# Output projection of a linear-attention block: eight float32 products a pair replaced by three float32r passes, with the result transposed afterwards

**Profiler page.** The page is one execution under the profiler, slowest core; times in us unless marked ns, Lnnn a source line. Parts: engine busy times, 40 slices in busy tenths (PEclk is TensorE's granted clock), DMA queues, the critical chain, the costliest instruction groups (busy, mean ns, idle before and its releaser), DMA issues.

```text
span 553.8 us, 19519 instructions
## 1 busy us (share of the span) xinstructions
PE 519.7 (94%) x8545; PEld 448.9 (81%) x8545; DVE 399.9 (72%) x1100; ACT 295.1 (53%) x577; POOL 74.3 (13%) x113
## 2 busy tenths in 40 slices
PE   3889799999999999999999999999999999999995
PEld 2677678977899788997889888898889987898894
DVE  5688776777687776778687776877768685667654
ACT  3556555556545565554754555545654547555341
POOL 4102002010220111201130101301112010101022
PEclk9999999999999999999999999999999999999999
DMA  6100000000000000000000000000000000000001
GB/s 199 33 3 22 2 2 3 21 2 3 1 22 2 2 21 1 23 2 22 1 2 21 4 21 1 11 12 3 21 2 2 3 11 13 1 2 4 21 1 39
DMA packets 12004, 8.13 MB, mean 15 GB/s; under 512 B 1552, under 2 KB 11408, under 8 KB 11920
## 3 DMA queue, kind: packets, MB, share of 16 engines
q1 hardware_dynamic: 7392, 4.79, 3.1%
q10 hardware_dynamic: 4528, 2.10, 1.4%
HBM read 4.79 MB, written 2.10 MB: 12 GB/s over the span
## 4 chain that ended last, share of the span: by engine, by line
PE 76%; DVE 13%; ACT 5%; issue 4%; POOL 1%; DMA 0%; SPq 0%; ACTq 0%; DVEq 0%; POOLq 0%
PE avs L605 10%; PE mx L396 9%; PE pr_q L438 7%; PE sc L571 7%; PE pr_k L438 6%; PE ks L529 5%; PE sc L438 4%; PE pr_k L536 4%; PE mx L421 4%; PE avs L588 4%; PE avs L438 4%; DVE probs L1019 3%; DVE kT L1003 2%; PE ks L553 2%; DVE state L1013 2%
## 5 line engine op out<-in xcount | busy, mean ns | idle before, releaser
L1019 DVE TENSOR_TENSOR probs<-sc,causal 128x512 f32<-128x512 f32 x128 | 82.1, 683 | 8.9 <-PE sc L571 8.8
L1003 DVE SCALAR_TENSOR_TENSOR kT<-e_k,r_k 128x512 f32<-128x512 f32 x64 | 44.1, 689 | 43.7 <-ACT r_k L833 43.7
L605 PE MATMUL avs<-v_aug,probs 128*64 128x65 f32 x2048 | 73.8, 225 | 0.0
L1003 DVE SCALAR_TENSOR_TENSOR qT<-e_q,r_q 128x512 f32<-128x512 f32 x64 | 44.0, 687 | 36.5 <-ACT r_q L840 36.2
L605 PEld LDWEIGHTS avs<-v_aug,probs 128*64 128x64 f32 x2048 | 64.9, 138 | 4.4
L839 ACT ACTIVATE e_q<-pr_q 128x512 f32<-128x512 f32 x64 | 38.4, 600 | 42.0 <-PE pr_q L438 42.0
L571 PE MATMUL sc<-qT,kT 64*64 64x128 f32 (+1 forms) x2048 | 59.3, 253 | 0.0
L396 PE MATMUL mx<-wo_sb,oT 128*128 128x128 f32 x448 | 59.2, 275 | 0.0
L857 ACT ACTIVATE state<-ks 128x65 f32<-128x65 f32 x64 | 14.5, 227 | 82.7 <-PE ks L553 82.6
L571 PEld LDWEIGHTS sc<-qT,kT 64*64 64x64 f32 x2048 | 48.7, 133 | 9.8 <-issue 6.3
L396 PEld LDWEIGHTS mx<-wo_sb,oT 128*128 128x128 f32 x448 | 55.0, 192 | 0.6
(11 more groups left out here) (193 smaller groups left out, 1037.8 us busy)
## 6 DMA issues: line engine op xcount, KB each, us to landing
x_in<-in_L_attn_x ACTq DMA_DIRECT2D x15, 64.0 KB, 2.3
x_in<-in_L_attn_x ACTq DMA_DIRECT2D x7, 128.0 KB
out<-x SPq DMA_DIRECT2D x7, 128.0 KB, 1.8
out<-x SPq DMA_DIRECT2D x14, 64.0 KB, 2.1
w_raw<-in_L_attn_Wv SPq DMA_DIRECT2D x1, 512.0 KB, 4.3
w_raw<-in_L_attn_Wk SPq DMA_DIRECT2D x1, 512.0 KB, 4.9
w_raw<-in_L_attn_Wq SPq DMA_DIRECT2D x1, 512.0 KB, 5.7
wo_sb<-in_L_attn_Wo SPq DMA_DIRECT2D x1, 512.0 KB, 7.0
```

What stands on the lines that cost most here:

```text
L605: last = pe.matmul(av_rows[r, e, c, 0:HEAD + 1], probs[:, p % 2, e, c, r], v_aug[:, c, p, e, 0:HEAD + 1], start=False, stop=(c == NC - 1), ...
L1003: dve.scalar_tensor_tensor(to[:, p % 3, :], e[:], 1.0, r[:], ALU.min, ALU.add).then_inc(phi_set, 1)
L1019: dve.tensor_tensor(probs[:, p % 2, e, :, :].rearrange("p (m n) t -> p m n t", n=2), sc[e][:].rearrange("p (m n t) -> p m n t", n=2, t=P), ...
```

**Timings so far.**

| what | value |
|---|---|
| time, median of 3 runs | 554.85 us (554.37 to 555.12) |
| profiled execution: time, span | 555.49 us, 553.8 us |
| TensorE matmuls (PE) busy | 519.7 us, 94% |
| VectorE (DVE) busy | 399.9 us, 72% |
| ScalarE (ACT) busy | 295.1 us, 53% |
| GpSimd (POOL) busy | 74.3 us, 13% |
| chain that ended last | PE 76%, DVE 13%, ACT 5%, issue 4%, POOL 1% |
| granted TensorE clock | 1.0 over the span |

**Computes.**

```python
_ln = layernorm
def attn(x, Wq, Wk, Wv, Wo):
    Q, K, V = phi(x @ Wq), phi(x @ Wk), x @ Wv          # phi(a) = elu(a) + 1
    S, z = cumsum(K outer V), cumsum(K)                  # causal, over the tokens
    out = (Q . S) / max(Q . z, 1e-6)                     # 16 heads of 64
    return out @ Wo                                      # 1024 -> 128
x1 = x + 0.5 * (_ln(x) @ sign(w).T)
u  = _ln(x1)
y1 = u + attn(_ln(u, g1, b1), Wq, Wk, Wv, Wo)
x2 = x1 + y1 + gelu(_ln(y1, g2, b2) @ Wf1) @ Wf2
out = x2 + 0.5 * (_ln(x2) @ sign(w).T)
```

**Patch.** The output projection of a pair is made with Wo as the stationary operand and the transposed output as the moving one: three float32r passes (high by high, low weights by high, high weights by low) over 512 columns. The result comes out transposed, so ScalarE copies it to `yT`, and TensorE turns it in four transposes (`turn_y`, a new use of `mx`) before VectorE adds it. ScalarE evicts each `turn_out` twice, to `oT_hi` in float32r and to `oT` in float32 (now two buffers); GpSimd makes the low part `oT_lo`, 128x512, for each pair. The even pairs' passes stand ahead of `turn_out`, not behind it; pairs 6 and 7 are both made in slot 4, and slot 5 has `turn_y`. Wo is split once, in turn 0, by ScalarE and VectorE. `x1_all` and `y0_all` become rings of four batches. The tail after the last turn follows suit.

```diff
-BACK = ["wo"]
+BACK = ["wo", "wo_T"]
...
-        x1_all = sb("x1_all", [P, B, T])
-        y0_all = sb("y0_all", [P, B, T])
+        x1_all = sb("x1_all", [P, KEPT, T])
+        y0_all = sb("y0_all", [P, KEPT, T])
...
-        oT = sb("oT", [P, NP, T])
+        oT = sb("oT", [P, 2, T])
+        oT_hi = sb("oT_hi", [P, NP, T], F32R)
+        oT_lo = sb("oT_lo", [P, NP, T], F32R)
+        yT = sb("yT", [P, T])
...  GpSimd
+            def low_out(b, p):
+                pool.wait_ge(oT_set, b * NP + p + 1)
+                pool.tensor_tensor(oT_lo[:, p, :], oT[:, p % 2, :], oT_hi[:, p, :].bitcast(F32), ALU.subtract) \
+                    .then_inc(oT_lo_set, 1)
...
+                for p in range(NP):
+                    if p == 0 and late is not None:
+                        inverse_root("ffn2", late + 1)
+                    if p == ffn1_slot(turn) and a is not None:
+                        second_inverse_root(a + 2)
+                        inverse_root("in", a + 2)
+                    if p == 5 and c is not None:
+                        inverse_root("ln2", c + 1)
+                    if p >= 2:
+                        low_out(b, p - 2)
...  TensorE
-                pe.wait_ge(oT_set, turn.back * NP + p + 1)
-                for c in range(NC):
-                    last = pe.matmul(mx[:, c * P:(c + 1) * P], oT[:, p, c * P:(c + 1) * P], wo_sb[:, p, :],
-                                     start=(p == 0 and c == 0), stop=(p == NP - 1), skip_group_check=True)
+                pe.wait_ge(oT_lo_set, turn.back * NP + p + 1)
+                last = out_passes(mx, p)
                 if p == NP - 1:
                     last.then_inc(mx_filled, 1)
+
+            def out_passes(to, p):
+
+                pe.matmul(to[:], wo_hi[:, p, :], oT_hi[:, p, :], start=(p == 0), stop=False)
+                pe.matmul(to[:], wo_lo[:, p, :], oT_hi[:, p, :], start=False, stop=False)
+                return pe.matmul(to[:], wo_hi[:, p, :], oT_lo[:, p, :], start=False, stop=(p == NP - 1))
+
+            def turn_y(turn):
+
+                mx_free(turn, "wo_T")
+                for c in range(NC):
+                    last = pe.transpose(mx[:, c * P:(c + 1) * P], yT[:, c * P:(c + 1) * P], ident[:])
+                last.then_inc(mx_filled, 1)
...  slot_a
-                elif 2 <= p <= 5 and turn.back is not None:
+                elif 2 <= p <= 4 and turn.back is not None:
                     out_projection(turn, 2 * p - 3)
+                elif p == 5 and turn.back is not None:
+                    turn_y(turn)
...
+            def slot_of_passes(turn, p):
+
+                if 1 <= p <= 4 and turn.back is not None:
+                    out_projection(turn, 2 * p - 2)
+                if p == 4 and turn.back is not None:
+                    out_projection(turn, 7)
...  slot_b
-                elif 1 <= p <= 4 and turn.back is not None:
-                    out_projection(turn, 2 * p - 2)
...  iteration
                         project_k(b, p + 2)
+                    slot_of_passes(turn, p)
                     if p >= 2:
                         turn_out(b, p - 2)
                     slot_b(turn, p)
...  ScalarE
                 act.wait_ge(out_turned, b * NP + (p + 1))
-                act.activation(oT[:, p, :], ks[:], ACT.Copy).then_inc(oT_set, 1)
+                act.activation(oT_hi[:, p, :], ks[:], ACT.Copy)
+                if b * NP + p >= 2:
+                    act.wait_ge(oT_lo_set, b * NP + p - 1)
+                act.activation(oT[:, p % 2, :], ks[:], ACT.Copy).then_inc(oT_set, 1)
...
+                    if p == 4 and turn.back is not None:
+                        copy_from_mx(turn, "wo", yT)
+                    if p == 3 and b == 0:
+                        act.activation(wo_hi[:], wo_raw[:], ACT.Copy).then_inc(wo_hi_set, 1)
...  VectorE
-                dve.wait_ge(mx_filled, turn.mx("wo"))
+                dve.wait_ge(mx_filled, turn.mx("wo_T"))
...
+                        dve.wait_ge(wo_hi_set, 1)
+                        dve.tensor_tensor(wo_lo[:], wo_raw[:], wo_hi[:].bitcast(F32), ALU.subtract) \
+                            .then_inc(wo_lo_set, 1)
...  tail, TensorE
-            for f in range(NF):
-                late_up(f)
+            late_up(0)
+            late_up(1)
+            for g in range(2):
+                pe.wait_ge(tail_yT_set, g + 1)
+                for c in range(NH):
+                    t = slice((g * NH + c) * P, (g * NH + c + 1) * P)
+                    last = pe.transpose((pr_q, pr_k)[g][:, c * P:(c + 1) * P], yT[:, t], ident[:])
+                last.then_inc(tail_yT_turned, 1)
+            late_up(2)
+            late_up(3)
```

More of the change, by code:

```diff
@@ L32 @@
 LARGEST = float(np.finfo(np.float32).max)
-USES_OF_MX = ["mlp_T", "gelu0", "gelu1", "gelu2", "gelu3", "wf2", "ffn1_T", "ffn1", "wo", "ffn2_T", "xn_T", "ffn2"]
+USES_OF_MX = ["mlp_T", "gelu0", "gelu1", "gelu2", "gelu3", "wf2", "ffn1_T", "ffn1", "wo", "wo_T", "ffn2_T", "xn_T", "ffn2"]
 FRONT = ["ffn1_T", "ffn1", "xn_T"]
-BACK = ["wo"]
+BACK = ["wo", "wo_T"]
 class Turn:
@@ L73, in macaron_kernel @@
     NH = NC // 2
+    KEPT = 4
     HALF = [slice(g * NH * P, (g + 1) * NH * P) for g in range(2)]
@@ L101, in macaron_kernel @@
         w_lo = sb("w_lo", [P, 3, HD], F32R)
-        wo_sb = sb("wo_sb", [P, NP, D])
+        wo_raw = sb("wo_raw", [P, NP, D])
+        wo_hi = sb("wo_hi", [P, NP, D], F32R)
+        wo_lo = sb("wo_lo", [P, NP, D], F32R)
         wf1_hi = sb("wf1_hi", [P, F], F32R)
@@ L226, in macaron_kernel @@
         oT_set = sem("oT_set")
+        oT_lo_set = sem("oT_lo_set")
+        wo_hi_set, wo_lo_set = sem("wo_hi_set"), sem("wo_lo_set")
+        tail_oT_lo_set, tail_yT_set, tail_yT_turned = sem("tail_oT_lo_set"), sem("tail_yT_set"), sem("tail_yT_turned")
+        tail_oT_hi_set = sem("tail_oT_hi_set")
         x3_stored = sem("x3_stored")
@@ L251, in _ @@
                 sp.dma_start(gb[:, i:i + 1], v.rearrange("(d o) -> d o", o=1)).then_inc(gb_loaded, 16)
-            sp.dma_start(wo_sb[:], Wo.rearrange("(q p) n -> p q n", p=P)).then_inc(back_w_loaded, 16)
+            sp.dma_start(wo_raw[:], Wo.rearrange("(q p) n -> p q n", p=P)).then_inc(back_w_loaded, 16)
             sp.dma_start(wf1_raw, Wf1).then_inc(back_w_loaded, 16)
@@ L320, in residual_sum @@
                     pool.wait_ge(x3_stored, c * 48)
-                pool.wait_ge(mx_drained, turns[c + 1].mx("wo"))
-                pool.tensor_tensor(x2[:], y1[:], x1_all[:, c, :], ALU.add).then_inc(sum_set, 1)
+                pool.wait_ge(mx_drained, turns[c + 1].mx("wo_T"))
+                pool.tensor_tensor(x2[:], y1[:], x1_all[:, c % KEPT, :], ALU.add).then_inc(sum_set, 1)
+            def low_out(b, p):
+                pool.wait_ge(oT_set, b * NP + p + 1)
+                pool.tensor_tensor(oT_lo[:, p, :], oT[:, p % 2, :], oT_hi[:, p, :].bitcast(F32), ALU.subtract) \
+                    .then_inc(oT_lo_set, 1)
             def iteration(turn):
-                a, c, late = turn.front, turn.back, turn.late
-                if a is not None:
+                b, a, c, late = turn.attn, turn.front, turn.back, turn.late
+                if b > 0:
+                    low_out(b - 1, NP - 2)
+                if a is not None and b > 0:
                     inverse_root("ffn1", a + 2)
+                if b > 0:
+                    low_out(b - 1, NP - 1)
                 if late is not None:
                     residual_sum(turn)
[L331 to L336, removed]
+                if a is not None and b == 0:
+                    inverse_root("ffn1", a + 2)
+                for p in range(NP):
[8 more added lines that the diff above has]
+                        low_out(b, p - 2)
             def chunks(g):
@@ L348, in _ @@
                 iteration(turn)
+            low_out(B - 1, NP - 2)
             residual_sum(tail)
@@ L354, in _ @@
                 pool.wait_ge(tail_y_set, g + 1)
-                pool.tensor_tensor(tail_x[:, HALF[g]], tail_y[:, HALF[g]], x1_all[:, B - 1, HALF[g]], ALU.add) \
+                pool.tensor_tensor(tail_x[:, HALF[g]], tail_y[:, HALF[g]], x1_all[:, (B - 1) % KEPT, HALF[g]], ALU.add) \
                     .then_inc(sum_set, 1)
@@ L686, in _ @@
             pe.wait_ge(wf1_lo_set, 1)
+            pe.wait_ge(wo_lo_set, 1)
             for turn in turns[1:]:
@@ L693, in tail_out_projection @@
                     pe.wait_ge(oT_set, (B - 1) * NP + p + 1)
[L694 to L702, removed]
+                if p < NP - 1:
+                    pe.wait_ge(oT_lo_set, (B - 1) * NP + p + 1)
+                else:
+                    pe.wait_ge(tail_oT_hi_set, 2)
+                    pe.wait_ge(tail_oT_lo_set, 2)
+                last = out_passes(pr_k, p)
+                if p == NP - 1:
+                    last.then_inc(tail_wo_filled, 1)
             def late_up(f):
@@ L947, in _ @@
                 act.wait_ge(tail_out_turned, g + 1)
-                act.activation(oT[:, NP - 1, HALF[g]], (ks[:], av[0])[g][:, 0:NH * P], ACT.Copy) \
```

(34 more changed lines are left out.)

**Outcome.** Slower: a run takes 2.8% more time than it did.

The changed kernel takes 570.38 us (570.0 to 572.68) against 554.85 us for the kernel before, four executions each: a ratio of 1.028, 95% interval 1.0257 to 1.0304. The range of the prediction ended at 562.

What follows compares the result with a forecast made beforehand. TensorE was taken to bound slots holding the output projection, a loop through three engines the short ones. 554.85 - 1 (turns 1 to 7) + 3 (turn 0) + 0.5 (tail) gave about 557 us, range 550 to 562.

Steps and rivals of the forecast that it cites:

- TensorE bounds the full slots, and a loop over ScalarE and VectorE the short ones: Slots with the output projection are TensorE-bound; short slots follow the transpose-to-states loop, 5.55 us inside a distance of 6.70.
- the 0.3 more that was forecast: Slot 6, where TensorE already waited 0.94 us for states: it waits some 0.3 us longer.
- a wait of 0.6: Slot 5, its passes gone: about 5.4 us of slot against a loop of some 6.05, a wait of 0.6 us.
- The price of the products: Output projection: a pair falls from eight records, 0.90 us, to three passes, 0.69; seven turns give 11.8 us back.
- Slots 3 and 4 still cover the loop with passes: Slots 3 and 4: passes still cover the loop, lengthened by the second eviction to some 6.05 us.
- eats the rest: Turns 1 to 7: passes moved ahead of the transposes eat the rest of the 1.2 us a turn.
- Turns 1 to 7: Turns with a projection: about even, say -1 us together, the loop taking back TensorE's gain of 8.6 us.
- Turn 0, +3 us: Turn 0, no projection to shrink: four slots at the loop cost 2 us, splitting Wo 1.
- splitting Wo: Turn 0: splitting Wo costs 1 us.
- The tail, +0.5 us: Tail: shorter passes traded for a longer eviction chain, +0.5 us.

**Why the prediction was wrong.**

Forecast were 557 us, 2.2 more than before; measured were 570.4, 15.5 more. The main cause: ScalarE's second eviction of the transposed output makes VectorE's keys 0.5 us later, GpSimd's subtraction beside them another 0.2, and the even pairs' passes, moved ahead of the transposes of output rows, no longer stand between these and the transposes of the keys, so TensorE gets there 0.8 us earlier and waits. With the passes put back behind the transposes, and nothing else changed, the kernel took 556.8 us instead of 570.4. With the second eviction left out, and the passes still ahead, it took 551.8. Either one takes the wait out of the full slots, so the two amounts overlap and do not add up.

- **TensorE bounds the full slots, and a loop over ScalarE and VectorE the short ones: right.** The prediction traced that loop from the transposes of output rows over eviction, exponentials, keys, masks, output rows and states back to the transposes. That view of the kernel before is borne out: with the second eviction added alone to the kernel before, the full slots kept their 6.70 us, the short slot 6 went from 5.77 to 6.11, and the whole from 555.0 to 560.5 us. In the changed kernel slot 6 took 6.15, near the 0.3 more that was forecast, but the added wait there is one of 0.27 for keys; the wait for states stayed at 0.94. In slot 5 a wait of 0.6 was forecast; TensorE waited 0.47 for keys and 0.26 for states.
- **The price of the products: right.** Three passes cost 0.69 us where eight records cost 0.90. With the passes behind the transposes a steady turn took 64.52 us against 65.20, so after the transposes of y and the longer loop 0.7 us a turn is left of it.
- **"Slots 3 and 4 still cover the loop with passes": this step failed.** The prediction compared the whole loop, 6.05 us, with the whole slot and forgot that it is left halfway, where TensorE turns the keys that VectorE has just made. Counted from the transposes of output rows, the keys were ready after 2.93 us in the kernel before, and TensorE's other work lasted until 4.03. In the changed kernel the keys are ready after 3.63, and the work ends after 3.21. TensorE waited 0.47 us there in three slots of each steady turn, and its total wait for keys rose from 2.9 to 16.8 us. The place of the passes was priced as a shift that "eats the rest" of the gain; its cost was a new wait. Turns 1 to 7 were forecast about 1 us shorter and came out 9.3 us longer, by the starts of the transposes. With the passes back behind the transposes they came out 4.2 us shorter.
- **Contention between GpSimd and VectorE: not in the sum.** GpSimd's 1.28 us subtraction starts when the second copy is done and still runs when VectorE begins the keys; they then took 0.89 us, not 0.69. With the subtraction cut to 4 columns all keys took 0.69 again, and a turn was 0.56 us shorter. That is a part of the loss, about 5 of the 15.5 us with turn 0 (an estimate from the starts of the transposes), and not its main cause. The Trainium skill, in "SBUF — State Buffer", section "Who interferes with whom", says that a VectorE instruction with two SBUF inputs contends with a GpSimd instruction that reads SBUF, that the shared ports are an exclusive lock, and that issue order decides who blocks. The trace agrees: the keys, two SBUF inputs, began later than the subtraction and grew by 0.2 us where they overlapped it by 0.34, and by 0.48 where they overlapped it by 0.62, while the masks, whose first input is in PSUM, stayed at 0.68 to 0.69 in the 47 places where they overlapped it.
- **Turn 0, +3 us: the total right, one of its two terms by luck.** Its slots took 2.9 us more. It has no projection to shorten, so the slots bound by the loop pay the eviction: forecast 2, and 2.0 with the second eviction alone. The other 1 us was put down to splitting Wo, and that showed no cost: with GpSimd's subtraction cut to 4 columns, and Wo still split, the first four distances between the transposes of turn 0 were 24.6 us together, as with the second eviction alone, against 25.5 in the changed kernel. The 0.9 is GpSimd's subtraction, which was not in the sum.
- **The tail, +0.5 us: mis-sized.** From the transposes of pair 5 of the last turn to the end it took 3.5 us more, 2.3 of that by its own longer chain. Two evictions per half, the low part, the copy of y and its transposes stand one behind the other in the chain, and the shorter passes leave TensorE idle. The chain of waits of the changed kernel shows it (start us, us, what):

```profile
538.47 0.45 PE ks L803 x2
...
538.94 0.38 ACT oT_hi L1011
539.32 0.28 ACT oT L1013
539.60 0.28 ACT oT_hi L1011
539.88 0.28 ACT oT L1013
...
540.25 0.44 DVE oT_lo L1266
...
540.83 0.47 PE pr_k L427
...
543.15 0.23 PE pr_q L813 x2
...
561.51 1.22 PE sc L714 x4
```

  From the transposes at 538.47 to the first pass of pair 7 at 540.83 the chain leads through four copies and a subtraction, and TensorE, with one pair's passes to do meanwhile, stands idle for 1.0 us; then ScalarE's copy of y and the last transposes, ended at 543.38, stand ahead of the layer norm. With the tail of the kernel before put back the kernel took 568.9 us, 1.5 less, and the tail itself 37.6 us instead of 39.9; put back together with the order it took 2.6 us off the 556.8. Some 1.0 us of the 3.5 is clock: the two groups of sign products at the end took 1.22 us each at a granted clock of 0.50 (the lower level, 1.2 GHz), in the profiled execution of the kernel before 0.71 and 0.73 at 1.00. The clock fell there with either tail, and also in the kernel before with the second eviction alone, so it is not charged to the change.

The head, 1.3 us shorter in the profiled execution, worked the other way; its code is unchanged, and its cause is open. With order and tail both undone, the kernel took 554.15 us against 555.18: what the float32r passes give is then about what the second eviction, the transposes of y and the low parts take.

**What to carry to other kernels.**

When work is moved along an engine's queue, check every consumer of the chain that it used to cover, not only the one that closes the loop: take the time from the common start until each result is ready, and until the bounding engine asks for it. Here the slack at the keys was 1.1 us, and 0.5 us of added eviction, 0.2 of contention and 0.8 less TensorE work in between turned it into a wait of 0.47 in three slots a turn. A cheaper product is worth its saving only where it does not also take away the cover of somebody else's latency, so put the passes where the engine would wait.

**What the runs showed of the hardware that was not expected.**

- VectorE's keys (two SBUF inputs), when they began after GpSimd's subtraction, grew by the overlap of the two recorded spans less some 0.14 us, and did not grow at a smaller overlap. They took 0.69 us at an overlap of 0.11 (GpSimd 232.64 to 233.68, keys from 233.57, in the kernel with one eviction) and 0.72 at 0.17; in the changed kernel 0.89 to 0.90 at 0.34 and 1.17 at 0.62. Where VectorE began first (an instruction of the same kind on the queries, overlap 0.43) it kept 0.69, and GpSimd took 1.56 instead of 1.28.
- A fill of 128x4096 by GpSimd, 3.51 us, stretched a 128x128 VectorE instruction with one input beside it from 0.40 to 3.82 us.
- The granted clock fell to 0.50 (1.2 GHz) for 3.4 us in turn 0 and again in turn 1 of one execution, that of the kernel with the 4-column subtraction, right after TensorE had waited 1.4 us for states; the distance between two transposes there was 6.56 us instead of 4.97. The changed kernel, with the same wait of 1.37 us in the same places, kept 1.00 and 4.97.
